# A two-layer graph network on one core: attention weights loaded a stage ahead, routed lookups moved into the down products, and the output used as the sums

**Profiler page.** One profiled execution on the slowest core, in us unless ns is written; L12 is line 12 of the kernel. 1 busy time (PEld: TensorE's weight loads), 2 busy tenths in 40 slices (PEclk: granted clock), 3 DMA queues, 4 the chain that ended last, 5 costly groups with the idle time before them and its releaser, 6 DMA issues. The chain is left out here.

```text
span 2485.1 us, 26904 instructions
## 1 busy us (share of the span) xinstructions
PE 2205.3 (89%) x7344; PEld 1258.0 (51%) x7345; DVE 1001.1 (40%) x2721; ACT 513.2 (21%) x900; POOL 286.9 (12%) x317
## 2 busy tenths in 40 slices
PE   5998979999989988884998899989899898799996
PEld 3444435444454454442543388834488644445553
DVE  7967874302035321222043464311355223634443
ACT  1112221110113022222110254211243112202111
POOL 1200000000000144441200000000000100013332
PEclk9999999999999999997999999989999899899998
DMA  4003000000004267666001000020000103048684
GB/s 119 1 0 112 1 1 17 0 17 0 0 1 135 64 146 167 151 151 151 1 0 59 0 1 1 1 92 0 1 1 1 39 0 127 12 152 274 194 259 115
DMA packets 77265, 159.34 MB, mean 64 GB/s; under 512 B 9133, under 2 KB 20440, under 8 KB 77116
## 3 DMA queue, kind: packets, MB, share of 16 engines
q1 hardware_dynamic: 59516, 115.62, 14.1%
q0 software_dynamic: 17664, 42.64, 8.7%
HBM read 122.06 MB, written 38.74 MB: 65 GB/s over the span
## 5 line engine op out<-in xcount | busy, mean ns | idle before, releaser
L1812 PE MATMUL bank<-arena 125*125 125x257 f32 x1600 | 355.7, 383 | 4.7 <-DVE arena L1731 4.7
L1812 PEld LDWEIGHTS bank<-arena 125*125 125x125 f32 x1600 | 302.2, 189 | 60.4 <-DVE arena L1731 6.3
L2057 PE MATMUL bank<-arena 128*128 x832 | 250.4, 451 | 25.5 <-issue 14.0
L937 PE MATMUL bank<-arena 125*128 125x500 f32 (+1 forms) x720 | 253.0, 512 | 2.3 <-ACT arena L957 2.3
L2057 PEld LDWEIGHTS bank<-arena 128*128 128x128 f32 x832 | 156.6, 194 | 140.8 <-issue 81.4
L1627 PE MATMUL bank<-arena 128*125 128x512 f32 x480 | 211.1, 600 | 8.7 <-DMA arena<-in_L_gnn_W 8.7
L465 PE MATMUL bank<-arena 128*125 128x512 f32 x480 | 213.9, 595 | 2.2 <-PEq L307 1.1
L2075 PE MATMUL bank<-arena 128*128 x360 | 175.3, 616 | 37.7 <-ACT arena L2103 29.8
L937 PEld LDWEIGHTS bank<-arena 125*128 125x128 f32 x720 | 135.6, 189 | 120.0 <-issue 110.1
L2149 DVE TENSOR_TENSOR arena<-bank,arena 128x384 f32<-128x384 f32 (+1 forms) x104 | 51.6, 497 | 307.7 <-PE bank L2057 306.6
L1790 ACT ACTIVATE arena<-arena 125x625 f32<-125x625 f32 x160 | 134.5, 901 | 102.4 <-DVE arena L1731 102.2
(11 more groups left out here) (324 smaller groups left out, 2178.7 us busy)
## 6 DMA issues: line engine op xcount, KB each, us to landing
arena<-in_L_ffn_expert_w SPq DMA_DIRECT2D x16, 1536.0 KB
arena<-in_L_ffn_re_w SPq DMA_DIRECT2D x32, 512.0 KB, 6.4
arena<-in_L_ffn_expert_w SPq DMA_DIRECT2D x16, 768.0 KB, 10.6
arena<-in_L_mix_Wqkv SPq DMA_DIRECT2D x6, 1024.0 KB, 16.4
arena<-in_L_ffn_expert_b SPq DMA_DIRECT2D x16, 384.0 KB
token_rows<-arena SPq DMA_DIRECT2D x2, 2500.0 KB
token_sums<-arena SPq DMA_DIRECT2D x20, 250.0 KB
arena<-in_L_gnn_W SPq DMA_DIRECT2D x1, 4096.0 KB, 12.8
```

Source lines behind the costliest of these rows:

```text
L937: last = pe.matmul(st.bank[4 + n % 4][:, 0:cn], h[:, s, f * P:(f + 1) * P], st.counts[:, s, c0:c0 + cn], start=(s == 0), stop=(s == NT - 1))
L1812: return pe.matmul(st.bank[n % OUTS][0:TS, 0:ONCOL], prob[:, u % 2, s, j * TS:(j + 1) * TS], st.slots[:, head + 1, s, :], start=(s == 0), ...
L2057: last = pe.matmul(st.bank[UP[b][h]][:, 0:WP], xt[b][:, k, :], rt.ring[:, bass.ds(r, 1), k * W + h * WP:k * W + (h + 1) * WP].rearrange("p ...
```

**Starting point.**

- time, median of 3 runs: 2489.71 us (2486.22 to 2492.75)
- the profiled execution: its time, its span: 2487.18 us, 2485.1 us
- mean granted TensorE clock: 0.962
- TensorE busy: 2205.3 us, 89%
- VectorE, ScalarE, GpSimd busy: 1001.1 us, 513.2 us, 286.9 us
- TensorE in 2200 to 2460 us (second routed stage): 245.73 us of 260 busy
- TensorE in 880 to 1000 us (first routed stage): 97.96 us of 120 busy
- DMA: 159.34 MB, mean 64 GB/s

**Computes.**

```python
def gat_conv(x, src, dst, W, a_src, a_dst, bias):          # x [1250, d_in], 4 heads of 256
    h = (x @ W).reshape(n, H, C)
    al_s = jnp.einsum('nhc,hc->nh', h, a_src)
    al_d = jnp.einsum('nhc,hc->nh', h, a_dst)
    e = jax.nn.leaky_relu(al_s[src] + al_d[dst], NEG_SLOPE)
    ...
    out = jax.ops.segment_sum(h[src] * alpha[:, :, None], dst, num_segments=n)
    return out.reshape(n, H * C) + bias

h = jax.nn.relu(gat_conv(x, src, dst, W1, a_src1, a_dst1, b1))   # W1 [512, 1024]
h = jax.nn.relu(gat_conv(h, src, dst, W2, a_src2, a_dst2, b2))   # W2 [1024, 1024]
return h @ Wfc + bfc                                             # Wfc [1024, 512]

# routed part of the first layer: 16 experts, 4 for each token, gelu, 512 -> 256 -> 512
for e in range(E):
    routed = routed + combine[:, e:e + 1] * _mlp(x, re_w1[e], re_b1[e], re_w2[e], re_b2[e])

# routed part of the second layer: 16 experts, 2 for each token, swiglu, 512 -> 2 * 384 -> 512
he = jnp.einsum('nd,edh->enh', xf, expert_w1) + expert_b1[:, None, :]
te = swiglu5(he, ...)
oe = jnp.einsum('enh,ehd->end', te, expert_w2) + expert_b2[:, None, :]
y = jnp.einsum('ne,end->nd', cw, oe)
return (y + z).reshape(shape)                                    # z: the shared expert
```

**Change tried.** A place of four blocks of 1024 columns at the arena's top holds the attention weights: the first weight is loaded in the mix stage ahead, the first half of the second weight in the first attend stage, and the linear weight in the second attend stage. The second half of the second weight is still loaded at the start of its own project stage, and the first tile's two products there run over the first half of the rows for both column halves before they wait for it. In the routed stages of both layers the hidden tile before is turned in the middle of the up product, the lookups of the next tile are made once, behind the first block of a down product, and are kept in registers. In the second layer's routed stage the output tensor takes the sums: the shared expert's rows are stored to it, row numbers start at 0 and not at 1, the sums' indirect DMA drops rows beyond the last node, and the copy at the end is gone.

```diff
@@ -369,7 +369,7 @@
...
-def stage_mix(nc, st, ar, mw, bout, temperature=None):
+def stage_mix(nc, st, ar, mw, bout, temperature=None, load=None):
@@ -413,6 +413,8 @@
...
             sp.dma_start(brow, bout.unsqueeze(0).to_broadcast([TS, D])).then_inc(b_loaded, 16)
+            if load is not None:
+                load(sp)
@@ -1018,7 +1020,8 @@
...
         nc.alloc_semaphore(name=f"{what}_{kind.top}") for what in ("w1_loaded", "w2_loaded", "sums_set"))
-    rt.table, rt.sums = st.table, st.sums
+    rt.table, rt.sums, rt.first_sum = (st.table, st.sums, 1) if out is None else (st.table, out, 0)
     rt.combine = ar.take(NT * total, TS)
@@ -1157,7 +1160,8 @@
...
                 sp.wait_ge(down_added, t + 1)
-                sp.dma_start(rt.sums[1 + t * TS:1 + (t + 1) * TS, :], st.res3[:, t, :]).then_inc(rt.sums_set, 16)
+                row = rt.first_sum + t * TS
+                sp.dma_start(rt.sums[row:row + TS, :], st.res3[:, t, :]).then_inc(rt.sums_set, 16)
@@ -1518,7 +1522,7 @@
...
                 link(dve.memset(rt.row_of[:, TILES:TILES + AHEAD, 1:2], 0))
-                link(dve.tensor_copy(rt.row_of[:, AHEAD:AHEAD + TILES, 0], to_row))
+                link(dve.tensor_scalar(rt.row_of[:, AHEAD:AHEAD + TILES, 0], to_row, rt.first_sum - 1.0, None, ALU.add))
                 link(dve.tensor_copy(rt.row_of[:, 0:TILES, 1], from_row))
@@ -1531,7 +1535,7 @@
...
-def stage_attention(nc, st, ar, ins):
+def stage_attention(nc, st, ar, ins, ew):
@@ -1548,11 +1552,31 @@
...
+    assert ar.at <= ew.at
     for layer in range(2):
         a_src, a_dst, bias = (ins[f"L1_gnn_{w}{layer + 1}"] for w in ("a_src", "a_dst", "b"))
-        stage_project(nc, st, region, spare, small, ins[f"L1_gnn_W{layer + 1}"], a_src, a_dst, bias, layer)
-        stage_attend(nc, st, region, rows, spare, diag, small)
-    stage_linear(nc, st, region, ins["L1_gnn_Wfc"], ins["L1_gnn_bfc"])
+        stage_project(nc, st, region, spare, small, ins[f"L1_gnn_W{layer + 1}"], a_src, a_dst, bias, layer, ew)
+        stage_attend(nc, st, region, rows, spare, diag, small, ew.load[layer + 1])
+    stage_linear(nc, st, region, ew, ins["L1_gnn_bfc"])
+def early_weights(nc, ar, ins):
+    ew = State()
+    ew.at = ar.at
+    flat = ar.take(KT * HEADS * HC)
+    ew.wide = flat.rearrange("p (k n) -> p k n", k=KT)
+    ew.linear = flat.rearrange("p (k n) -> p k n", k=2 * KT)
+    ew.loaded = [nc.alloc_semaphore(name=f"early_loaded{i}") for i in range(3)]
+    def load(i, to, rows):
+        return lambda sp: sp.dma_start(to, rows.rearrange("(k p) n -> p k n", p=P)).then_inc(ew.loaded[i], 16)
+    ew.load = [load(0, ew.wide, ins["L1_gnn_W1"]), load(1, ew.wide, ins["L1_gnn_W2"][0:KT * P, :]),
+               load(2, ew.linear, ins["L1_gnn_Wfc"])]
+    return ew
@@ -1571,12 +1595,12 @@
...
-def stage_project(nc, st, region, spare, small, weight, a_src, a_dst, bias, layer):
+def stage_project(nc, st, region, spare, small, weight, a_src, a_dst, bias, layer, ew):
...
     K = KT if layer == 0 else 8
-    w = w_flat[:, 0:K * HEADS * HC].rearrange("p (k n) -> p k n", k=K)
+    late = w_flat[:, 0:KT * HEADS * HC].rearrange("p (k n) -> p k n", k=KT)
     junk = spare[0:TS, 0:2 * HC].rearrange("p (b c) -> p b c", b=2)
@@ -1588,7 +1612,8 @@
...
         def _(sp):
-            sp.dma_start(w, weight.rearrange("(k p) n -> p k n", p=P)).then_inc(w_loaded, 16)
+            if layer == 1:
+                sp.dma_start(late, weight[KT * P:K * P, :].rearrange("(k p) n -> p k n", p=P)).then_inc(w_loaded, 16)
             for i, a in enumerate((a_src, a_dst)):
@@ -1610,23 +1635,36 @@
...
+            def product(t, half, ks):
+                n = 2 * t + half
+                if n >= 4 and ks[0] == 0:
+                    pe.wait_ge(half_placed, n - 3)
+                for k in ks:
+                    x = st.turned[:, k, t * TS:(t + 1) * TS] if layer == 0 else gt[:, t % 2, k, :]
+                    w = ew.wide[:, k] if k < KT else late[:, k - KT]
+                    last = pe.matmul(st.bank[n % 4][0:TS, :], x, w[:, half * 512:(half + 1) * 512],
+                                     start=(k == 0), stop=(k == K - 1))
+                if ks[-1] == K - 1:
+                    last.then_inc(half_ready, 1)
             if layer == 1:
                 turn(0)
-            pe.wait_ge(w_loaded, 16)
+            pe.wait_ge(ew.loaded[layer], 16)
             for t in range(NT):
...
                     pe.wait_ge(tile_placed, 2 * (t + 1))
-                for half in range(2):
-                    n = 2 * t + half
-                    if n >= 4:
-                        pe.wait_ge(half_placed, n - 3)
-                    for k in range(K):
-                        x = st.turned[:, k, t * TS:(t + 1) * TS] if layer == 0 else gt[:, t % 2, k, :]
-                        last = pe.matmul(st.bank[n % 4][0:TS, :], x, w[:, k, half * 512:(half + 1) * 512],
-                                         start=(k == 0), stop=(k == K - 1))
-                    last.then_inc(half_ready, 1)
+                if layer == 1 and t == 0:
+                    for ks in (range(KT), range(KT, K)):
+                        if ks[0]:
+                            pe.wait_ge(w_loaded, 16)
+                        for half in range(2):
+                            product(t, half, ks)
+                else:
+                    for half in range(2):
+                        product(t, half, range(K))
@@ -1666,7 +1704,7 @@
...
-def stage_attend(nc, st, region, rows, spare, diag, small):
+def stage_attend(nc, st, region, rows, spare, diag, small, load):
@@ -1694,6 +1732,7 @@
...
         block = ctx.enter_context(nc.Block())
+        block.sync(load)
@@ -1837,13 +1876,13 @@
...
-def stage_linear(nc, st, region, weight, bias):
+def stage_linear(nc, st, region, ew, bias):
...
     w_flat, a_rows, gt = region_views(region)
-    w = w_flat[:, 0:8 * D].rearrange("p (k n) -> p k n", k=8)
+    w = ew.linear
     with ExitStack() as ctx:
         sem = stage_semaphores(nc, ctx)
-        w_loaded, b_loaded, res_biased = sem("w_loaded"), sem("b_loaded"), sem("res_biased")
+        b_loaded, res_biased = sem("b_loaded"), sem("res_biased")
         tile_turned, tile_placed, y_ready, y_added, summed = (
@@ -1869,7 +1907,7 @@
...
             turn(0)
-            pe.wait_ge(w_loaded, 16)
+            pe.wait_ge(ew.loaded[2], 16)
             for t in range(NT):
@@ -1954,6 +1992,7 @@
...
         sums = rt.sums
+        bounds = {} if out is None else dict(bounds_check=NODES - 1, oob_is_err=False)
@@ -1970,9 +2009,6 @@
...
                 sp.wait_ge(sums_read[1], 32)
-            else:
-                sp.dma_start(out, sums[1:NODES + 1, :]).then_inc(sums_read[0], 16)
-                sp.wait_ge(sums_read[0], 16)
@@ -1995,7 +2031,7 @@
...
                     out=sums, out_offset=bass.IndirectOffsetOnAxis(ap=own_row[b][:, 0:1].bitcast(mybir.dt.uint32), axis=0),
-                    in_=y[b], in_offset=None, compute_op=ALU.add).then_inc(landed[b], 16)
+                    in_=y[b], in_offset=None, compute_op=ALU.add, **bounds).then_inc(landed[b], 16)
@@ -2047,17 +2083,24 @@
...
-            def raise_up(g, b):
-                e, r = expert_of(pe, g), ring_of(pe, g)
+            def place_of(g):
+                return expert_of(pe, g), ring_of(pe, g)
+            def raise_up(g, b, e, r, between):
                 pe.wait_ge(w1_loaded, e * 32 + 32)
...
                 pe.wait_ge(xt_placed, g + 2)
-                for h in range(PARTS):
-                    for k in range(KT):
-                        last = pe.matmul(st.bank[UP[b][h]][:, 0:WP], xt[b][:, k, :],
-                                         rt.ring[:, bass.ds(r, 1), k * W + h * WP:k * W + (h + 1) * WP].rearrange("p a n -> p (a n)"),
-                                         start=(k == 0), stop=(k == KT - 1))
-                    last.then_inc(up_ready, 1)
+                steps = [(h, k) for h in range(PARTS) for k in range(KT)]
+                for n, (h, k) in enumerate(steps):
+                    if n == len(steps) // 2:
+                        between()
+                    last = pe.matmul(st.bank[UP[b][h]][:, 0:WP], xt[b][:, k, :],
+                                     rt.ring[:, bass.ds(r, 1), k * W + h * WP:k * W + (h + 1) * WP].rearrange("p a n -> p (a n)"),
+                                     start=(k == 0), stop=(k == KT - 1))
+                    if k == KT - 1:
+                        last.then_inc(up_ready, 1)
@@ -2066,8 +2109,9 @@
...
-            def bring_down(g, b):
-                e, r = expert_of(pe, g), ring_of(pe, g)
+            def bring_down(g, b, r, e, between):
                 pe.wait_ge(w2_loaded, e * 16 + 16)
@@ -2075,26 +2119,48 @@
...
                                      start=(f == 0), stop=(f == F - 1))
+                    if f == 0:
+                        between()
                 last.then_inc(down_ready, 1)
...
+            nothing = lambda: None
             pe.nop().then_inc(down_ready, 1)
...
             turn(1, 1, 16)
```

(53 more changed lines are left out.)

**Predicted.** The prediction took TensorE, 89% busy, to bound the kernel, so its idle time and the tail count. Its terms, 28 + 9 + 9 + 11 = 57 us, led from 2490 to 2433 us, between 2416 and 2454.

**Effect.** Change in run time: -2.6%.

The changed kernel takes 2426.48 us (median of 4 runs, 2422.64 to 2426.81), against 2490.36 us for the kernel before in the same comparison. The ratio is 0.9742, with a 95% interval of 0.9725 to 0.9759, so some 64 us are gone. The profiled execution took 2422.64 us, its span is 2420.5 us, and the mean granted clock of TensorE is 0.968 where it was 0.962.

What follows compares the result with a forecast made beforehand.

Steps and rivals of the forecast that it cites:

- the attention as 28 us: Attention part: loading weights a stage ahead removes three TensorE waits, 30.4 us together, less small remainders; counted as 28 us.
- the copy at the end as 11 us: End of the kernel: the sums land in the output themselves, so the time from the copy's issue goes, 11 us.
- The bounds check on GpSimd: Second layer's routed stage: the check adds work on GpSimd, taken to be small, with no figure given.
- 9 us, with 17 as the bound: First routed stage: TensorE gains roughly 0.5 us a tile over 48 tiles, but GpSimd's chain limits this to 9 us.
- 9 us, 0.34 us a tile: Second routed stage: turning the hidden tile amid the up product hides 0.34 us before each of about 28 down products.
- The danger named: Routed stages: two lookups amid down products stall TensorE, some 1.5 us for each of 76 tiles, about 2547 us; slower 0.03.
- the sum, 57 us: Whole kernel: gains of 28, 9, 9 and 11 us added together, from 2490 to 2433 us.

**Why the prediction was right in its time and wrong in the size of its terms.**

The main cause of the measured outcome is the early loading of the three attention weights: alone it made the kernel 37 us faster (interval 32 to 43) of the 64 us. TensorE's waits for the weights were 8.7, 11.8 and 9.9 us in the trace before, 30.4 us together, of which 1.0 us stays as the wait at a stage switch. Most of the rest is TensorE's clock behind those waits, some 7 us.

- **The prediction took the attention as 28 us: the waits, less something for the stage switch and the late half of a weight. This was too small.** The step that failed is that a wait was priced as its idle time alone; the early loads alone measured 37 us. In the 10 us behind each wait the granted clock was 0.74, 0.75 and 0.80, a mix of its two levels of 1.2 and 2.4 GHz, and without the waits it was 1.00, all at 2.4 GHz; that is 7.1 us of lost time. With the loads left late, but TensorE busy through the three waits with products of no use, the clock stayed at 1.00 and the kernel took 2480.4 us against 2488.7 us, a gain of 7.7 us (4.2 to 11.4), though each weight landed as late as before. The Trainium skill, TensorE: Matmul & The Clock Gate, section "HAM oscillation — how this bites in real kernels", describes how a wait for a DMA lets TensorE's clock fall, so that the next stretch of products starts at half rate. The trace agrees, with the clocks just given. Of what the prediction took off, 1.0 us at the first stage's switch remained and nothing was lost to the late half of the second weight: it landed at 1604.3 us while the products of the early half, begun at 1598.17, still ran (they are half of 32 records in 14.0 us, so about to 1605.2).
- **The prediction took the copy at the end as 11 us. This was too large.** With the output used as the sums alone, the kernel took 2481.9 us against 2488.7 us, a gain of 6.2 us by the ratio (3.0 to 9.2). The step that failed is that everything behind the copy's issue was counted as its own. GpSimd's drain of 4.8 us, begun when the last sum has landed, ran beside the copy before and stands alone now. The bounds check on GpSimd cost nothing that shows: the sums' instruction takes 1.59 us in both traces.
- **In the first routed stage the prediction counted 9 us, with 17 as the bound, because GpSimd's chain of sums that wait for earlier sums sets the pace there. The mechanism held; the size was too large.** The stage became 6.0 us shorter in the changed kernel and 0.8 us with the new order of TensorE in the routed stages alone. With the sums' waits for earlier sums left out, the same new order shortened it from 280.1 to 258.3 us, so the chain hides most of what TensorE gains. Why it was 6.0 us in one kernel and 0.8 in the other, whose code for this stage is the same, no run settles; the traces of four kernels with the old order there spread by 3.3 us (283.0 to 286.3), so single executions cannot tell much.
- **In the second routed stage the prediction counted 9 us, 0.34 us a tile. It was 14.0 us in the changed kernel and 10 us with the new order alone, so the term was too small.** TensorE does set the pace there, and the gap before each down product is gone. The step that failed is that the gap was read as the idle time that the profile shows, which counts from the modelled end of the turns: the starts of two down products lay 9.14 us apart before and lie 8.50 apart after, 0.64 us a step. Not all of that is gained over 28 tiles (17.9 us would be), as the first down product comes 20.9 us behind the stage's first turn (2155.2 to 2176.1), where it was 19.1 (2200.4 to 2219.5).
- **The danger named, that the two lookups amid a down product stall TensorE by some 1.5 us a tile and make the kernel slower, came only in small.** Down products of the second routed stage run without a break in the trace after. In the first routed stage they do break: from 880 to 1110 us TensorE stood 15.6 us, 37 times and at most 0.9 us, before records of down products, where it had been 4.8 us, 4 times. Even so the new order gained 21.8 us in this stage once the sums did not wait.

That the sum, 57 us, came near the measured 64 is in part luck, because the terms missed to both sides: 37 for 28 and 6 for 11, and in the routed stages 16 for 18 with the new order alone (10 to 23). The three parts, each measured alone, add up to some 60 us, which agrees with 64 within their intervals.

**What to carry to other kernels.**

A wait of some 10 us on TensorE cost more here than its idle time (7.1 us more over three waits): look at the granted clock behind a wait as well, and add the lost share. When the last transfer of a program is taken away, look for what ran beside it, here a drain of GpSimd (an instruction at the end of its block), because that ends the program next. And where two engines need nearly the same time for a stage, a faster order on one shows little until the other's chain is loosened as well (0.8 to 6.0 us against 21.8 here). Read the gain of a step from start to start, since the idle time behind modelled ends was too small here (0.34 us shown, 0.64 us gained).

**What the runs showed of the hardware that was not expected.**

GpSimd's drain at the end of a routed stage takes 4.80 to 4.97 us, in the kernel before and after, and begins some 5 us behind the issue of the last sum, the time in which that sum lands. A sum's indirect DMA stands in the profile for 1.59 us, while 4.7 to 9.1 us (median 5.0) pass from its issue to its landing in the trace of the kernel before, where the profile shows the landing. The Trainium skill, Perfetto Trace Analysis, section "DMA Instruction — SWDGE (GPSIMD)", says that the profile's end of such an instruction is the end of writing descriptors and not of moving the data. The trace agrees: 1.59 us stand against 4.7 or more, and it is the landing that the chain of sums waits for (70.8 us in 880 to 1110 us before).
